# Order of small loads, sums and query blocks between the two passes of a linear-attention layer with feed-forward

## The edit

Five moves, with no operation added or left out:

- SyncE: the loads of x for super-tile 1 are issued before two query transfers and not after them; `disha2` is loaded as soon as the stores out of `qst[0]` have landed, and no longer after those out of `qst[1]` too.
- GpSimd: the two `bo` additions of super-tile 0 go behind the last K tile (`a_kb`) and behind the issues of W1's second quarter. The issues of W1's third quarter also wait for the stores out of `qst[0]`. In the first super-tile of pass B the `bo` additions of super-tile 1 stand one ahead of Wf's sums and one behind the second sum; they stood behind the second and the fourth.
- ScalarE: the normalisation of the first half of super-tile 1 is done between the passes, that of the second half at `c == 1`; they were at `c == 2` and `c == 5`.
- VectorE: the second copy of x1's transposed tile is taken from ScalarE and stands behind query block `QL + 8`; the bfloat16 x1 of that half is written behind block `QL + 6` and not `QL + 5`, the float32 one at the end.
- TensorE: that transpose stands behind all query blocks.

```diff
--- before.py
+++ after.py
@@ -946,16 +946,18 @@
             sy.wait_ge(f_ks, 1)
             sy.dma_start(g1b[:, :], g1_d).then_inc(s_g1, 16)
             sy.dma_start(be1b[:, :], be1_d).then_inc(s_g1, 16)
+            sy.wait_ge(f_kvz, 2)
+            x_in(sy, 1, 0)
+            x_in(sy, 1, 1)
             q_store(sy, NG - 2, 1)
-            sy.wait_ge(f_kvz, 2)
             sy.wait_ge(a_kb, T)
             sy.dma_start(qs1[:, :, :, :], qt_d[1]).then_inc(s_q1, 16)
-            x_in(sy, 1, 0)
-            x_in(sy, 1, 1)
             sy.wait_ge(f_q, 4)
             for h in range(2):
                 wf_in(sy, h)
             q_store(sy, NG - 1, 0)
+            sy.wait_ge(s_qst[0], 32 * NG)
+            sy.dma_start(dsh2[:, :], dsh_d).then_inc(s_dsh, 16)
             q_store(sy, NG - 1, 1)
             sy.wait_ge(s_xbst, 16 * (T - 8))
             sy.wait_ge(s_xeo, 96)
@@ -964,20 +966,22 @@
             gp.wait_ge(a_mem, 6)
             gp.wait_ge(a_q, Q0)
             gp.dma_start(bob[:, :], bob_d).then_inc(s_bo, 16)
-            gp.wait_ge(s_bo, 16)
-            bo_add(gp, 0, 0)
-            bo_add(gp, 0, 1)
             for c in (29, 30):
                 gp.dma_start(w2_v[c][:, :], w2_d[c * P:(c + 1) * P, :]).then_inc(s_w2, 16)
             gp.wait_ge(a_k, T)
             for w in range(NCH):
                 gp.dma_start(w1_v[1][:, w, :],
                              w1_d[w * P:(w + 1) * P, D:2 * D]).then_inc(s_w1[1], 16)
+            gp.wait_ge(s_bo, 16)
+            gp.wait_ge(a_kb, T)
+            bo_add(gp, 0, 0)
+            bo_add(gp, 0, 1)
             gp.wait_ge(f_ks, 1)
             gp.dma_start(b2b[:, :], b2b_d).then_inc(s_b2, 16)
             t_rstd(gp, 0, 0)
             t_rstd(gp, 0, 1)
             gp.wait_ge(f_m, 16)
+            gp.wait_ge(s_qst[0], 32 * NG)
             for w in range(NCH):
                 gp.dma_start(w1_v[2][:, w, :],
                              w1_d[w * P:(w + 1) * P, 2 * D:3 * D]).then_inc(s_w1[2], 16)
@@ -1016,12 +1020,12 @@
             z_inv(3)
             q_exp(sc, QL + 3)
             q_exp(sc, QL + 4)
+            src_norm(sc, 1, 0)
             x1_cast(sc, 0, 0)
             q_exp(sc, QL + 5)
             q_exp(sc, QL + 6)
             x1_out(sc, 0, 0, sbf[1])
             q_exp(sc, QL + 7)
-            x1_out(sc, 0, 1, hbf)
             q_exp(sc, QL + 8)
             q_exp(sc, QL + 9)
 
@@ -1092,16 +1096,19 @@
             v.scalar_tensor_tensor(hm[:, :], hm[:, :], mvt[1][:, 0:1], g1b[:, :], ALU.subtract,
                                    ALU.mult).then_inc(b_gt, 1)
             q_out(v, QL + 5)
+            q_out(v, QL + 6)
             v.wait_ge(b_gt, n)
             v.wait_ge(b_rt, n)
             v.wait_ge(b_tx, 1)
             v.scalar_tensor_tensor(nb[:, :], hm[:, :], rt[1][:, 0:1], be1b[:, :], ALU.mult,
                                    ALU.add).then_inc(b_x1b, 1)
-            q_out(v, QL + 6)
+            q_out(v, QL + 7)
+            q_out(v, QL + 8)
+            v.wait_ge(b_tx, 2)
+            v.tensor_copy(x1T[0][:, :, P:2 * P], chunks(hbf)).then_inc(b_xT, 1)
+            q_out(v, QL + 9)
             v.scalar_tensor_tensor(hm[:, :], hm[:, :], rt[1][:, 0:1], be1b[:, :], ALU.mult,
                                    ALU.add).then_inc(b_x1, 1)
-            for n in range(QL + 7, NCH * NG):
-                q_out(v, n)
 
         def pe_f(te):
             def m_proj(j):
@@ -1184,8 +1191,8 @@
             x1_tr(te, 0, 0, sbf[1])
             q_proj(te, QL + 7)
             q_proj(te, QL + 8)
+            q_proj(te, QL + 9)
             x1_tr(te, 0, 1, hbf)
-            q_proj(te, QL + 9)
 
 
 
@@ -1194,9 +1201,7 @@
             if i == 0:
                 sy.wait_ge(b_at, 4)
                 q_in(sy, 2)
-                sy.wait_ge(s_qst[0], 32 * NG)
                 sy.wait_ge(s_qst[1], 32 * NG)
-                sy.dma_start(dsh2[:, :], dsh_d).then_inc(s_dsh, 16)
                 for h in range(2, 16):
                     sy.wait_ge(b_ws, h - 1)
                     wf_in(sy, h)
@@ -1238,6 +1243,7 @@
                                  ALU.add).then_inc(b_ws, 1)
 
             if i == 0:
+                bo_add(gp, 1, 0)
                 for h in range(8):
                     w_sum(h)
                     if h < 4:
@@ -1245,8 +1251,8 @@
                             gp.dma_start(w1_v[3][:, w, :],
                                          w1_d[w * P:(w + 1) * P, 3 * D:4 * D]
                                          ).then_inc(s_w1[3], 16)
-                    if h in (1, 3):
-                        bo_add(gp, 1, h // 2)
+                    if h == 1:
+                        bo_add(gp, 1, 1)
                 t_rstd(gp, 1, 0)
                 w_sum(8)
                 w_sum(9)
@@ -1305,8 +1311,8 @@
                     src_norm(sc, i + 1, 1)
                 if c in (3, 4, 6, 8) and not post:
                     den_out(sc, 1, c // 2 - 1, sbank[0 if c in (3, 6) else 1])
-                if c in (2, 5) and not post:
-                    src_norm(sc, 1, c // 4)
+                if c == 1 and not post:
+                    src_norm(sc, 1, 1)
                 if c == (16 if post else 18) and pre:
                     x1_cast(sc, i + 1, 0)
                 if c == 20 and not post:
```

## The computation

```python
def layernorm(x, g, b): ...                     # mean, variance, eps 1e-5
s  = layernorm(x, 1, 0)
Q, K, V = elu(s@Wq + bq) + 1, elu(s@Wk + bk) + 1, s@Wv + bv
KV = einsum('shd,shm->hdm', K, V)               # sum over all 4096 rows
Z  = 1 / (einsum('shd,hd->sh', Q, K.sum(rows)) + 1e-6)
o  = einsum('shd,hdm,sh->shm', Q, KV, Z)
x1 = layernorm(s + o@Wo + bo, g1, be1)
y  = gelu(x1@W1 + b1)@W2 + b2
xa = x + layernorm(x1 + y, g2, be2)
n  = layernorm(xa, 1, 0)
out = xa + n@Wf.T + pooled(n)@disha             # disha: 64 rows, added to Wf as disha2
```

## Where the time went without the edit

| | |
|---|---|
| median of 3 runs | 1542.52 us (1541.21 to 1591.0) |
| profiled execution, own time | 1538.95 us |
| its span, slowest core of the page | 1536.2 us (cores 1530.3 to 1536.7) |
| PE busy | 1487.8 us (97%) |
| DVE busy | 975.6 us (64%) |
| ACT busy | 516.1 us (34%) |
| POOL busy | 418.3 us (27%) |
| granted TensorE clock, mean per core | 0.993 to 0.997 |
| chain that ended last | PE 88%, DMA 4%, DVE 3%, issue 2%, POOL 1%, ACT 1% |

### Its profile

The page is one execution under the profiler, slowest core; times in us unless marked ns, Lnnn a source line. Parts: engine busy times, 40 slices in busy tenths (PEclk is TensorE's granted clock), DMA queues, the critical chain, the costliest instruction groups (busy, mean ns, idle before and its releaser), DMA issues.

```text
span 1536.2 us, 26466 instructions; the slowest of 8 cores (1530.3 to 1536.7 us)
## 1 busy us (share of the span) xinstructions
PE 1487.8 (97%) x9065; PEld 889.8 (58%) x9240; DVE 975.6 (64%) x1083; ACT 516.1 (34%) x922; POOL 418.3 (27%) x404
## 2 busy tenths in 40 slices
PE   5999999999899999999999999999999999999997
PEld 2444444444556666666666666666666666666664
DVE  4676666667757657576758566575657585665334
ACT  2344444445522323232332323232323333232221
POOL 3223232322464222213222222222132222222111
PEclk9999999999989999999999999999999999999998
DMA  9969888989852212222131322222131312121121
GB/s 197 195 174 211 196 195 181 196 182 201 168 135 72 76 56 83 59 66 85 54 83 49 90 49 77 55 84 65 60 90 49 89 49 84 49 76 56 55 70 41
DMA packets 141024, 157.52 MB, mean 103 GB/s; under 512 B 94688, under 2 KB 102880, under 8 KB 140896
## 3 DMA queue, kind: packets, MB, share of 16 engines
q1 hardware_dynamic: 119568, 123.06, 27.6%
q0 software_dynamic: 14112, 25.70, 12.2%
q10 hardware_dynamic: 7216, 7.08, 1.3%
HBM read 117.53 MB, written 41.94 MB: 104 GB/s over the span
## 4 chain that ended last, share of the span: by engine, by line
PE 88%; DMA 4%; DVE 3%; issue 2%; POOL 1%; ACT 1%; DVEq 0%; SPq 0%; ACTq 0%; POOLq 0%
PE psH L1402 27%; PE psY L1380 26%; PE psY L619 13%; PE psS L901 7%; PE psS L718 6%; PE psS L590 6%; DMA arena<-Wv 2%; DMA arena<-WfT 1%; PE psH L598 1%; DMA qt_s<-arena 1%; DVE arena L829 1%; PE psS L808 1%; POOL arena L1237 0%; PE psY L1582 0%; POOL arena L358 0%
## 5 line engine op out<-in xcount | busy, mean ns | idle before, releaser
L1402 PE MATMUL psH<-arena 128*128 128x256 bf16 x4096 | 533.2, 273 | 0.0
L1380 PE MATMUL psY<-arena 128*128 128x512 bf16 x1881 | 495.6, 380 | 9.1 <-ACT arena L1302 2.4
L1302 ACT ACTIVATE arena<-psH,arena 128x256 bf16<-128x256 f32 x512 | 242.9, 475 | 760.9 <-PE psH L1402 758.8
L1402 PEld LDWEIGHTS psH<-arena 128*128 128x128 bf16 x4096 | 401.9, 98 | 143.8 <-issue 1.1
L1380 PEld LDWEIGHTS psY<-arena 128*128 128x128 bf16 x2000 | 195.9, 98 | 131.5 <-issue 5.1
L829 DVE RECIPROCAL arena<-arena 128x512 f32<-128x512 f32 x60 | 200.8, 3346 | 62.2 <-ACT arena L819 62.2
L619 PE MATMUL psY<-arena 128*128 128x512 bf16 x917 | 208.7, 379 | 2.1 <-DVE arena L520 0.7
L619 PEld LDWEIGHTS psY<-arena 128*128 128x128 bf16 x944 | 91.0, 98 | 105.2 <-issue 1.1
L770 POOL TENSOR_TENSOR arena<-arena 128x1024 f32<-128x1024 f32 x32 | 69.7, 2183 | 231.4 <-ACT arena L765 117.2
L713 POOL TENSOR_TENSOR arena<-arena 128x1024 f32<-128x1024 f32 x32 | 68.1, 2130 | 219.1 <-ACT arena L708 219.1
L335 POOL TENSOR_TENSOR arena<-arena 128x1024 f32<-128x1024 f32 x29 | 67.6, 2331 | 203.2 <-DVE arena L526 202.7
(11 more groups left out here) (133 smaller groups left out, 1307.2 us busy)
## 6 DMA issues: line engine op xcount, KB each, us to landing
arena<-x SPq DMA_DIRECT2D x64, 512.0 KB, 5.4
xb_s<-arena SPq DMA_DIRECT2D x32, 512.0 KB, 6.3
arena<-W POOLq DMA_DIRECT2D x64, 256.0 KB, 6.7
arena<-xb_s SPq DMA_DIRECT2D x32, 512.0 KB, 3.2
out<-arena SPq DMA_DIRECT2D x31, 512.0 KB, 3.0
arena<-qt_s SPq DMA_DIRECT2D x16, 512.0 KB, 3.6
qt_s<-arena ACTq DMA_DIRECT2D x26, 256.0 KB, 9.2
arena<-WfT SPq DMA_DIRECT2D x16, 256.0 KB, 3.1
```

What stands on the lines that cost most here:

```text
L1302: sc.activation(h_buf(n)[:, :], hbank[n % 2], AF.Gelu, bias=b1c[:, c:c + 1]).then_inc(b_g, 1)
L1380: ii = te.matmul(ybank[k], h_buf(n)[:, (k // 2) * P:(k // 2 + 1) * P], w2_v[c][:, (k % 2) * HALF:(k % 2 + 1) * HALF], start=(c == 0), stop ...
L1402: ii = te.matmul(hbank[n % 2], w1_v[c // NCH][:, w, (c % NCH) * P:(c % NCH + 1) * P], x1T[i % 2][:, w, :], start=(w == 0), stop=(w == NCH ...
```

## Measured

Run time stayed within half a per cent, down by 0.33%.

The kernel with the change took 1536.11 us (median of 11 runs) beside 1540.88 us for the kernel before, measured again with it: a ratio of 0.9967, 95% interval 0.9958 to 0.9977. That is 5.1 us, between 3.5 and 6.5 us. The ratio leaves out the slow runs, those in which the cores of one die or both ran at a lower granted clock, while the two medians are over all runs; so the medians differ by 4.8 us and not by 5.1. The profiled execution took 1535.11 us (1538.95 before).

The account below looks back on a forecast made before the run. TensorE, busy 97% of the span, was taken to bound the kernel; only holes between about 355 and 446 us could close. 1.0 + 1.5 + 3.5 = 6.0 us off 1542.5 gave 1536.5 us, range 1531.5 to 1543.0 us.

Parts of the forecast that it names:

- third hole: Transpose in super-tile 1: of TensorE's 3.1 us wait for ScalarE's cast and 1.5 us of clock, 3.5 us would go.
- The last K output: Before pass B: with GpSimd's bo additions behind it, TensorE's 1.2 us wait for it would give about 1.0 us back.
- The query scaling: TensorE's 2.1 us wait for a query scaling on VectorE, counted to give 1.5 us back.
- the new place of the bo addition: GpSimd's bo addition of super-tile 1, which ran beside the query scaling, now comes earlier; counted at 1.5 us.
- The copy on VectorE: Moved transpose and VectorE's copy lighten ScalarE's path to the first GELU but hold TensorE behind the copy: about zero.

## Review

### Why the prediction was right, and where its steps were not

**The total.** The forecast was 6.0 us, from 1542.5 to 1536.5 us; measured were 5.1 us (ratio 0.9967, interval 0.9958 to 0.9977) and a median of 1536.11 us. That holes between the passes and the first super-tile of pass B are all that can change was nearly right: from super-tile 1's second transpose to the end, every core of both traces took 1078.8 to 1081.1 us, 0.6 us less in the mean with the change.

**The main cause** is the order in which disha2 is loaded: behind the first query store alone, with W1's third quarter held until then. That part alone on the kernel before gave a ratio of 0.9974, 4.0 of the 5.1 us. With all of the change but that part (disha2 late again) the ratio was 0.9990. The two halves of the part were not run apart. The path is the one that the forecast named for its third hole, TensorE's wait at the first transpose of super-tile 1: the second query store, loads of Wf, GpSimd's sums, rstd of super-tile 1, x1, cast, transpose. In the means of the cores rstd was done 42.8 us after the start of pass B and not 48.9, and TensorE began the transpose at 46.1 and not 52.2 us: 6.0 us sooner in both cases. With disha2 late again they were back at 47.1 and 50.4 us; with disha2 early alone they stood at 44.7 and 48.2 us.

**The last K output, forecast to give 1.0 us back, cost time in the trace.** Its own duration fell from 1.5 to 3.0 us to 1.23 us on all cores, as said. The step that failed is that TensorE's wait would fall with it. Two loads of W2, which stood behind the bo additions in GpSimd's list, now went ahead of them and ran beside the loads of x. ScalarE then waited 1.7 to 2.8 us between the two halves of x, with the last K exponential behind. TensorE waited 2.1 to 3.0 us for the K output on four of eight cores, and the stretch from the last K sums to pass B grew by 1.6 us in the mean, to 42.0 us at most. With those two loads issued behind the bo additions again it was 36.8 us at most, and the wait between the halves of x was gone. The Trainium skill, page "DMA: Bandwidth & Descriptors", section "Issuing engines are not separate DMA queues", says that transfers started by different engines run on the same 16 DMA engines and interleave; the trace agrees, as two loads that GpSimd issued held up those of SyncE: ScalarE waited 1.7 to 2.8 us for the second half of x with them beside it, and not at all without. On the time of the slowest core neither this loss nor its removal shows: with the two loads moved back the ratio was 0.9973, with the bo additions early again 0.9971.

**The query scaling, forecast at 1.5 us, is no term of its own.** The forecast added the wait for VectorE's last query scaling (2.1 us) and the wait at the transpose as if each could be saved by itself. This step failed. In the kernel before, every core waited another 1.65 to 3.4 us at the transpose behind it, for a cast that hung on rstd and not on the scaling, so that a shorter wait at the scaling alone would have been waited out there. One run shows the like: with x, normalisation and bo of super-tile 1 back in their old places the stretch from the start of pass B to the attention was 0.6 us shorter than with the whole change, 25.9 us beside 26.6, and the transpose began at the same time, 46.0 us beside 46.1.

The cause that the forecast put first, the new place of the bo addition, was wrong too. With disha2 back in its late place and the additions left in their new ones, TensorE waited 2.8 us in the mean for the scaling, as in the kernel before (2.8 us; 0.5 us with the change). What counts is when disha2 releases GpSimd's list. In the kernel before, two sums, DMA issues and a bo addition came down on the scaling, which took 3.4 to 5.1 us; with the change it took 0.69 to 1.4 us. The stretch to the attention lost 3.6 us: 2.3 of this wait, 0.7 as the first GELU comes earlier, and the rest from lower clock that three cores of the kernel before showed there. In the kernel before each of the eight cores also had a window of 6 us between 418 and 430 us with a granted clock of 0.72 to 0.74, behind the wait for the scaling; with the change it was 1.00 there on all of them. All this brought TensorE to the transpose sooner, where rstd decided.

The Trainium skill, page "SBUF — State Buffer", section "Who interferes with whom", says that a VectorE operation with two inputs in SBUF contends with a GpSimd operation that reads SBUF. The trace agrees: the scaling has two such inputs and, with disha2 late again, lasted 4.05 us in place of 0.69 while GpSimd's sums and bo addition ran.

**The transpose, forecast at 3.5 us, is where the whole gain of this part lies.** rstd came 6.0 us sooner, inside the forecast 5 to 8, and with it the transpose by 6.0 us, beside 1.5 + 3.5 = 5.0 us that the forecast had for both holes. But the forecast's way of counting it, that most of the wait and of its clock goes, did not come true: TensorE came sooner too, so that its wait for the cast fell only from 2.9 to 2.1 us in the mean. Behind the transpose the clock still fell on three cores (four before), and that stretch lost only 0.4 us. rstd still hangs on the second query store (15.12 us), which holds back the rest of Wf.

**The copy on VectorE, forecast at about zero, shows in one stretch but not clearly in the time.** With it back on ScalarE TensorE waited 2.11 us and not 1.45 to 1.66 before its first product with W2, and the stretch from the start of pass B to the attention was 1.0 us longer. rstd was done 1.3 us later there, counted from the start of pass B, and the transpose began 1.7 us later; but pass B itself began 0.9 us sooner in the mean. The ratio was 0.9977 beside 0.9967, with intervals that overlap. After a wait of 2.11 us, 7 of the 24 cores of the three kernels with the copy on ScalarE (the one before, that with disha2 early alone, and this one) ran at 1.2 GHz for a while; of the 40 cores of the five kernels with it on VectorE, which waited 1.45 to 1.66 us, none did there.

**The terms as they came**, in the mean of the cores: -1.6 us up to pass B in place of +1.0; 6.0 us from there to the transpose and 0.4 behind it in place of 1.5 + 3.5. That makes 4.8 us. So the total was near in part by luck: a term of the wrong sign met two others whose sum was forecast 1.4 us too small.

### What to carry to other kernels

When a small load gates a list of operations on a slow engine, look at what else runs when the load lands: the list comes down all at once and may meet another engine's operation that feeds TensorE. Before an operation is put behind a wait, ask which transfers are let through ahead of it, and whose data they delay. Two waits one behind the other are not two gains: follow what the later one hangs on, and if that does not hang on the first, the later one takes up whatever the first gives back. And price a hole in TensorE's work with the slower clock that follows it, on all cores and not on the slowest one.

### What the runs showed of the hardware

A short VectorE operation can lose to several GpSimd operations in a row, not to one only: a scaling of 0.69 us lasted 6.39 us on one core of the kernel with disha2 late again, across a sum of 1.28, two DMA issues of 1.10 together, a bo addition of 2.14 and another sum of 1.27 us.

Whether TensorE falls to 1.2 GHz behind one and the same wait is not fixed. Behind 2.11 us it fell on 3 of 8 cores of the kernel before, on 4 with the copy back on ScalarE, and on none with disha2 early alone. So single profiles differ by 1.7 us in one stretch for a reason that no line of the kernel shows.

Behind the wait at the first transpose of super-tile 1 it went by the length of the wait at either end. On the 19 cores that waited 1.22 to 2.04 us the stretch to the second transpose took 9.56 or 9.57 us. On the 25 that waited 3.19 to 6.70 us it took 10.8 us or more; on the two of them in the kernel before and the two in the kernel after the granted clock fell to 0.72 or less in a window of 6 us. Between 2.13 and 3.18 us it took 10.8 us or more on 15 of 20 cores and 9.56 or 9.57 us on the other five.
